# Macaron block: output projection and gated network on pairs of tiles, one-operation sine, a keys-only tile, new orders

### Which function is being tuned?

```python
def attn_layer(x, Wqkv, qs, ksc, Wo):              # x (1, n, 128), 16 heads of 64
    q, k, v = split(x @ Wqkv)
    q, k = l2norm(q) * qs, l2norm(k) * ksc
    q = q * cos * scale + rotate_half(q) * sin * scale
    k = k * cos / scale + rotate_half(k) * sin / scale
    out = local_attention(q, k, v)                 # windows of 32, each with the one before
    return out @ Wo
def ffn_layer(x, g, bln, W1, b1, W2, b2):
    a, gate = split(layernorm(x) * g + bln) @ W1 + b1   # 341 wide each
    return a * gelu(gate) @ W2 + b2
def macaron_half(x):                               # DEPTH = 6
    for i in range(6):
        x = attn_layer(shift_tokens(x), ...) + x
        x = ffn_layer(shift_tokens(x), ...) + x
    return x
x = x + 0.5 * macaron_half(layernorm(x))
x = x + causal_attention(layernorm(x)) @ Wproj     # one head of 128
x = x + 0.5 * macaron_half(layernorm(x))           # the same weights
```

### What was edited?

In block 0 the tiles go through the pipeline in pairs. The q, k, v and attention operations stay one tile wide; output projection, layer norm and gated network work on a unit of two tiles, 256 columns wide (in block 1 a unit stays one tile). The hidden columns of a pair fill a bank each for gate and up, and a third bank for the last chunk of both. Each half of the sine, two VectorE operations of 256, becomes one operation of 512 that reads its halves in reverse. In block 1's third layer the first of the four tiles computes only keys and values. The lists of steps and the bank tables of all engines are new; the weights of the causal attention's keys and queries share space with the gate and are loaded at the end of block 0. The diff is cut to its core; the other lists of steps change in the same way.

```diff
+UNIT = 2
...
+        oT = sb("oT", [P, PAIRS, UNIT * TILE])
+
+
+        fxc = sb("fxc", [P, UNIT * TILE])
+        fxsq = sb("fxsq", [P, UNIT * TILE])
+        fxn = fxsq
+        gate = sb("gate", [P, 3, UNIT * TILE])
+        hid = sb("hid", [P, 3, UNIT * TILE])
+
+        awq = gate[:, 0:2, 0:P]
         wvp = sb("wvp", [P, P])
-        awvt, awproj = gate[:, 0, :], gate[:, 1, :]
-        on2 = fxh
+        awvt, awproj = gate[:, 0, 0:P], gate[:, 1, 0:P]
+        on2 = fxn[:, 0:P]
...
-        STAGES = 11
-        LAYER_STAGES = 4
...
+        BANKS = [[Banks(qk=[2, 6, 5, 7], v=[4, 0], q=[4, 4], k=[3, 2], s=[3, 4], p=[1, 4], o=[7, 1], y=7, mean=0, var=5, spread=4, gate=0, up=3, down=4, rest=2),
+                  Banks(qk=[5, 1, 5, 6], v=[6, 1], q=[2, 6], k=[7, 2], s=[7, 3], p=[5, 1], o=[0, 6], y=0, mean=5, var=2, spread=2, gate=7, up=1, down=0, rest=3)],
...
+        KEYS_ONLY = {(DEPTH + DEPTH // 2 - 1, TILES - QT)}
+
+        class Unit:
+            def __init__(self, L, n, tiles, t, size, bank):
+                self.L, self.n, self.t, self.bank = L, n, t, bank
+                self.first, self.last = t == tiles[0], t + size - 1 == tiles[-1]
+                self.tiles, self.width = [], size * TILE
+                self.cols = slice(t * TILE, (t + size) * TILE)
+                first = n % UNIT * TILE if size == 1 else 0
+                self.half = slice(first, first + self.width)
...
+                        if (L, t) in KEYS_ONLY:
+                            unit = None
+                        elif blk == 1 or t % UNIT == 0:
+                            size = 1 if blk else UNIT
+                            with_unit = [i for i in tiles if (L, i) not in KEYS_ONLY]
+                            unit = Unit(L, u, with_unit, t, size, BANKS[blk][(j + size - 1) % len(BANKS[blk])])
...
+            units = [[now[t + i] for i in range(UNIT)] for now in of_layer[:DEPTH] for t in range(0, TILES, UNIT)]
...
+        def hidden_part(f, up, k, n):
+            bank, place = (f.bank.gate, f.bank.up)[up], k
+            if len(f.tiles) == UNIT and k == 2:
+                bank, place = f.bank.rest, up
+            return banks[bank][0:n, place * f.width:(place + 1) * f.width]
+
...
+        FOR_KEYS = ("round_x", "rest_of_x", "tables", "floor_sums", "refine", "log_sums", "first_guess",
+                    "transpose_k", "place_k", "halo", "project_v", "place_v", "carry_v", "next_trig")
+
+        def needed(tile, op, *part):
+            if not tile.keys_only or op.__name__ in FOR_KEYS:
+                return True
+            by_chunk = ("project_qk", "squares", "cosine", "sine", "sum_squares", "rotate", "normalise_qk")
+            return op.__name__ in by_chunk and part[0] >= HALVES
+
...
-            def project_out(d):
+            def project_out(a):
+                d = a.unit
                 if d.first:
                     pe.wait_ge(ld_o[d.L % 2], (d.L // 2 + 1) * 16)
-                done(pe, ot_done, d)
+                done(pe, ot_done, d.tiles[-1])
                 bank = take_bank(pe, d.bank.y, (y_done, d.n + 2))
                 for pr in range(PAIRS):
-                    last = nc.tensor.matmul(bank[:, 0:TILE], wo[:, d.L % 2, pr, :], oT[:, pr, :],
+                    last = nc.tensor.matmul(bank[:, 0:d.width], wo[:, d.L % 2, pr, :], oT[:, pr, 0:d.width],
                                             start=(pr == 0), stop=(pr == PAIRS - 1))
                 last.then_inc(wo_done, 1)
...
+            def ffn_in(f, up):
                 for k, (off, n) in enumerate(HCH):
-                    last = nc.tensor.matmul(bank[0:n, k * TILE:(k + 1) * TILE],
-                                            w1[:, f.L % 2, first_col + off:first_col + off + n], fxn[:, :],
-                                            start=True, stop=True, skip_group_check=True)
+                    first = off + (0 if up else HIDDEN)
+                    last = nc.tensor.matmul(hidden_part(f, up, k, n), w1[:, f.L % 2, first:first + n],
+                                            fxn[:, f.half], start=True, stop=True, skip_group_check=True)
                 return last
-            def ffn_gate(f):
+            def ffn_gate(a):
+                f = a.unit
                 if f.first:
                     pe.wait_ge(ld_ffn[f.L % 2], (f.L // 2 + 1) * 64)
                 done(pe, xn_done, f)
-                ffn_in(f, HIDDEN, take_bank(pe, f.bank.gate, (gelu_done, f.n + 2))).then_inc(gate_done, 1)
-
-            def ffn_up(f):
+                take_bank(pe, f.bank.gate, (gelu_done, f.n + 2))
+                if len(f.tiles) == UNIT:
+                    take_bank(pe, f.bank.rest, (hid_done, f.n + 2))
+                ffn_in(f, 0).then_inc(gate_done, 1)
+
+            def ffn_up(a):
+                f = a.unit
                 if f.first:
                     pe.wait_ge(ld_ffn[f.L % 2], (f.L // 2 + 1) * 64)
                 done(pe, xn_done, f)
-                ffn_in(f, 0, take_bank(pe, f.bank.up, (hid_done, f.n + 2))).then_inc(up_done, 1)
...
             def full_step(s, at):
-                if s == 4:
+                if s == 2:
                     values_and_out(pe)
-                run(at[5], scores, 0)
-                run(at[5], transpose_q, 1)
-                run(at[8], ffn_down)
-                run(at[7], variance)
-                if final(at[7]):
+                run(at[4][1], project_v, 1)
+                run(at[4][1], project_v, 0)
+                run(at[2][0], project_qk, 3)
+                run(at[4][1], transpose_p, 1)
+                run(at[3][0], scores, 1)
+                run(at[4][1], transpose_p, 0)
+                if final(at[4][1]):
+                    seam_means(pe, 0)
+                run(at[3][1], transpose_q, 0)
+                run(at[2][1], project_qk, 1)
+                run(at[3][1], transpose_q, 1)
+                run(at[2][1], project_qk, 0)
+                run(at[3][1], transpose_k, 0)
+                run(at[5][1], variance)
+                if final(at[5][1]):
                     seam_means(pe, 2)
-                run(at[3], project_qk, 0)
-                run(at[5], transpose_k, 1)
-                run(at[6], transpose_p, 1)
-                run(at[3], project_qk, 2)
-                run(at[6], transpose_p, 0)
-                if final(at[6]):
-                    seam_means(pe, 0)
-                run(at[7], spread)
-                if final(at[7]):
+                run(at[4][1], p_times_v)
+                if final(at[4][1]):
+                    seam_means(pe, 1)
+                run(at[3][1], scores, 0)
+                run(at[3][1], transpose_k, 1)
+                run(at[3][0], project_v, 0)
+                run(at[3][0], project_v, 1)
+                run(at[2][1], project_qk, 3)
+                run(at[3][1], scores, 1)
+                run(at[5][1], spread)
+                if final(at[5][1]):
                     seam_variance(pe, 1)
-                run(at[5], scores, 1)
-                run(at[3], project_qk, 1)
-                run(at[3], project_qk, 3)
-                run(at[7], ffn_gate)
-                run(at[6], p_times_v)
-                if final(at[6]):
-                    seam_means(pe, 1)
-                run(at[5], project_v, 0)
-                run(at[7], ffn_up)
-                if final(at[7]):
+                run(at[2][1], project_qk, 2)
+                run(at[3][0], transpose_p, 0)
+                run(at[3][0], transpose_p, 1)
+                run(at[4][1], project_out)
+                run(at[5][1], ffn_gate)
+                run(at[2][0], transpose_q, 1)
+                run(at[5][1], ffn_up)
+                if final(at[5][1]):
                     seam_variance(pe, 2)
-                run(at[4], transpose_q, 0)
-                run(at[6], project_out)
-                run(at[4], transpose_k, 0)
-                run(at[5], project_v, 1)
-                run(at[6], mean)
-                if final(at[6]):
+                run(at[6][1], ffn_down)
+                run(at[4][1], mean)
+                if final(at[4][1]):
                     seam_variance(pe, 0)
+                run(at[1][0], project_qk, 1)
+                run(at[1][0], project_qk, 0)
+                run(at[2][0], transpose_q, 0)
+                run(at[2][0], transpose_k, 0)
+                run(at[1][0], project_qk, 2)
+                run(at[3][0], p_times_v)
+                run(at[2][0], scores, 0)
+                run(at[2][0], transpose_k, 1)
...
             def place_o(d):
                 done(act, pv_done, d)
-                before(act, wo_done, d)
+                before(act, wo_done, d.unit)
                 for wl in range(2):
                     last = nc.scalar.activation(
-                        oT[:, :, :].rearrange("p j (u w q) -> p j u w q", u=2, w=2)[:, :, :, wl, :],
+                        oT[:, :, d.place].rearrange("p j (u w q) -> p j u w q", u=2, w=2)[:, :, :, wl, :],
```

(180 more changed lines are left out.)

1078 lines of the change are left out of this document (522 added, 556 removed).

### What does the profiler show before the change?

The page is one execution under the profiler, slowest core; times in us unless marked ns, Lnnn a source line. Parts: engine busy times, 40 slices in busy tenths (PEclk is TensorE's granted clock), DMA queues, the critical chain, the costliest instruction groups (busy, mean ns, idle before and its releaser), DMA issues. The chain is left out here.

```text
span 2078.9 us, 88244 instructions; the slowest of 8 cores (2069.0 to 2078.9 us)
## 1 busy us (share of the span) xinstructions
PE 1971.1 (95%) x32727; PEld 1690.1 (81%) x32727; DVE 1782.1 (86%) x4317; ACT 1670.3 (80%) x3210; POOL 1730.2 (83%) x2192
## 2 busy tenths in 40 slices
PE   4999999999999999999999999999999789987887
PEld 3788888888888888888888888888886567776776
DVE  6899899999999999999999999999984679777874
ACT  1799888988989988898898998888884368776774
POOL 4999888998889988899988998899971489877863
PEclk7999999999999999999999999999999999999998
DMA  6111212112121121211212112211211021121111
GB/s 169 38 41 44 73 49 58 44 51 71 41 70 42 44 75 45 62 43 50 72 41 71 41 43 81 55 46 42 73 41 29 1 61 54 43 81 58 49 47 27
DMA packets 69065, 112.51 MB, mean 54 GB/s; under 512 B 9914, under 2 KB 39362, under 8 KB 66979
## 3 DMA queue, kind: packets, MB, share of 16 engines
q1 hardware_dynamic: 68644, 106.86, 18.1%
HBM read 46.93 MB, written 0.13 MB: 23 GB/s over the span
## 5 line engine op out<-in xcount | busy, mean ns | idle before, releaser
L1221 POOL TENSOR_TENSOR qk<-raw,scratch 128x512 f32<-128x512 f32 x468 | 599.8, 1282 | 59.9 <-PE bank L347 42.4
L1260 POOL TENSOR_TENSOR qk<-qk,inv 128x512 f32<-128x512 f32 x468 | 480.0, 1048 | 0.2 <-POOL inv L1248 0.2
L628 ACT ACTIVATE scratch<-bank 128x512 f32<-128x512 f32 x468 | 268.0, 595 | 168.4 <-PE bank L337 152.4
L335 PE MATMUL bank<-w_hi,x_hi 128*128 128x512 f32 x702 | 336.0, 479 | 21.6 <-issue 7.5
L919 DVE TENSOR_TENSOR scratch<-bank,tab 128x256 f32<-128x256 f32 x936 | 345.2, 410 | 2.9 <-issue 0.6
L928 DVE TENSOR_REDUCE sums<-scratch 128x8 f32<-128x512 f32 x468 | 315.4, 676 | 15.9 <-ACT scratch L628 12.3
L909 DVE TENSOR_TENSOR raw<-bank,tab 128x512 f32<-128x512 f32 x468 | 317.0, 679 | 0.4 <-ACT scratch L628 0.3
L1266 POOL TENSOR_TENSOR scratch<-scratch,rinv 128x512 f32<-128x512 f32 x234 | 243.1, 1043 | 76.3 <-DVE rinv L951 47.2
L617 ACT ACT_TABLE_LOAD x230 | 295.1, 1283 | 6.6 <-issue 2.5
L347 PE MATMUL bank<-identf,qk 128*128 128x128 f32 x1872 | 285.7, 278 | 10.2 <-POOL qk L1260 5.2
L336 PE MATMUL bank<-w_lo,x_hi 128*128 128x512 f32 x702 | 283.0, 403 | 0.0
(11 more groups left out here) (163 smaller groups left out, 3665.8 us busy)
## 6 DMA issues: line engine op xcount, KB each, us to landing
v_area<-v_area SPq DMA_DIRECT2D x234, 192.0 KB, 3.3
wraw<-w_qkv_dram SPq DMA_DIRECT2D x12, 1536.0 KB, 8.2
v_area<-v_area SPq DMA_DIRECT2D x105, 128.0 KB, 2.3
trig_sb<-trig_dram SPq DMA_DIRECT2D x96, 128.0 KB, 3.3
wo<-w_o_dram SPq DMA_DIRECT2D x12, 512.0 KB, 4.6
w<-w_dram SPq DMA_DIRECT2D x12, 341.0 KB
w<-w_dram SPq DMA_DIRECT2D x12, 128.0 KB
xm<-x_t_dram SPq DMA_DIRECT2D x1, 1024.0 KB, 5.7
```

Source lines behind the costliest of these rows:

```text
L335: nc.tensor.matmul(out[:, :], hi, w_part(w_hi, a.L, k), start=True, stop=False)
L1221: nc.gpsimd.tensor_tensor(qk[:, i, :], cosp[:, i, :], sinp[:, i, :], ALU.add).then_inc(rope_done[i], 1)
L1260: nc.gpsimd.tensor_tensor(heads(qk[:, i, :]), heads(qk[:, i, :]), per_head(rnorm[:, i, :]), ALU.mult).then_inc(norm_done[i], 1)
```

### How fast was the old version?

| what | value |
|---|---|
| median of 3 runs | 2081.47 us (2081.19 to 2146.61) |
| the profiled execution | 2080.67 us, span 2078.9 us |
| busy share PE, DVE, ACT, POOL | 95%, 86%, 80%, 83% |
| block 0, seam, block 1 | to about 1560 us, to about 1690 us, to the end |
| first projection matmul (512 columns) behind scores, and the next | 0.34 us, 0.23 us from start to start |
| ACT_TABLE_LOAD | 230 in all, 1283 ns each |
| 1700 to 2060 us: waits of TensorE behind DMA of v_area / behind the VectorE subtraction L940 | 8.6 us / 6.9 us |

### What was predicted before the run?

TensorE alone was taken to set block 0's pace, with block 1 looser. The sum was 2081 - 19 - 9 - 10 + 3 = 2046 us, 8 times in 10 between 1995 and 2080.

### What happened to the run time?

Slower: a run takes 1.3% more time than it did.

The changed kernel took 2105.3, 2107.3 and 2111.6 us against 2081.2 and 2081.5 us for the kernel before; the ratio is 1.0128 (95% interval 1.0092 to 1.0165). The change made the kernel slower by 1.3%, where 1.7% faster was forecast. The profiled execution has a span of 2104.8 us.

A forecast was written before the change was run, and what follows sets the result against it.

The forecast's parts named there:

- less switching on TensorE in block 0: Block 0: pairs and the new order recover about 0.2 us a tile on TensorE, 96 x 0.2 = 19 us saved.
- the keys-only tile: Block 1: computing only keys and values removes somewhat over half of one tile's work, about 9 us saved.
- smaller waits in block 1: Block 1: lighter VectorE and ScalarE with new orders close some 10 us of about 40 us idle in 360.
- the longer fill and the seam: Filling a pipeline in pairs and loading weights later at the seam between blocks give back about 3 us.
- an outside case: Block 0: TensorE waits on whole pairs, 0.5 us a tile, ending near 2095 us; chance of slower 0.05.
- The rival that wide matmuls are cheap: Block 0: mostly fixed matmul cost, 256 columns near 0.17 us, about 80 us more saved; over 2% faster, chance 0.38.
- Relief of engines that do not bound: Block 0: one-operation sine (about 0.56 us a tile), wider VectorE operations and half the GELU table loads relieve non-bounding engines.

### Why was the prediction wrong?

The forecast was 2046 us, from 2081: -19 us for less switching on TensorE in block 0, -9 for the keys-only tile, -10 for smaller waits in block 1, and +3 for the longer fill and the seam. The measured change is +26 us. Three terms failed: the ends of block 0, the waits in its steady steps, and the waits of block 1.

**The main cause of the slowdown, and the first term that failed: the ends of block 0, about +25 us where +3 was forecast.** A pipeline that steps by pairs keeps two tiles at every stage, and its first and last steps are twice as coarse. The prediction gave the ends one number without a row; it never laid out the last pair's chain. With two layers in place of six in both kernels, a third of the tiles, block 0 was still 29.4 us longer than before (541.8 to 571.2 us), against 39.4 us with six layers (1548.1 to 1587.5). The difference of the two comparisons is what steady steps cost, 10.0 us for 64 tiles or 15 us for all 96, and leaves 24 us that are paid once; in the mean of all eight cores it is 26 us. Marks on TensorE show where. The stretch from the first projection to the layer norm's mean of the second tile went from 62.1 to 78.7 us, the one from the last such mean to the causal attention from 12.6 to 28.6 us, and with two layers both grew by nearly the same, 17.6 and 16.2 us. By these marks the ends are even 33 us longer. But there are 118 more matmul records ahead of the first of these marks, so some of the 33 us is work that was only moved.

In the fill TensorE is not busy for 19.0 us, where it was 9.3. In the last 28.6 us, the drain, the chain is mean, variance, spread, gate and up, GELU, product, down, each twice as wide, and the other engines have little to do (from 1595 to 1623 us VectorE is busy 12.5 of 28 us, ScalarE 5.4 and GpSimd 3.0):

```profile
1594.85 0.59 PE L477 MATMUL bank<-xB,mean_w 128*128 128x256 f32 x2
...
1623.40 1.91 PE L1905 MATMUL bank<-xT,gate 128*128 128x512 f32 x2
```

These two lines of the changed kernel's timeline of TensorE bound the drain. The later load of the causal attention's weights, the other part of the +3, shows no wait of TensorE there.

**What the forecast had not thought of: TensorE's clock in that drain.** TensorE was busy without a rest from 1585 to 1595 us, then only 2.07 of 4 us up to 1599 us, with waits of 0.2 to 1.3 us, and from there to 1608 us the granted clock was 0.50, the lower level of 1.2 GHz and not 2.4; its mean from 1595 to 1623 us was 0.62. Twelve gate and up records took 5.26 us where they take 2.59 us at full clock. With 34 idle matmuls put into the waits the clock stayed at 1.00 and the drain was 21.6 us long (22.3 in the mean of all cores, against 27.5), so 5 to 7 us of it are the half clock. The Trainium skill, page "TensorE: Matmul & The Clock Gate", section "What's actually happening", says that the throttled state is the default and activity releases it; by that rule, busy waits should hold the clock up, and the trace of the run with idle matmuls agrees (1.00 against 0.62). In the fill the clock hardly differs (0.83 from the first projection to the first pair's mean, 0.85 up to the second tile's mean in the kernel before).

**The second term that failed, and as large a miss: the saving in block 0 was there, and new waits ate it.** The forecast was 0.2 us a tile, 19 us. From two layers to six, TensorE's busy time grew by 15.74 us a tile before (1530.5 less 523.1, by 64) and by 15.56 after, so the work fell by 0.18 us a tile, close to the forecast. But the time in which TensorE was not busy, which fell by 1.2 us before, now grew by 20.3 us, 0.32 us a tile. The steps therefore got slower by 0.16 us a tile, where the sum had them 0.2 faster: it put new waits at nothing. Over 96 tiles that is +15 us where -19 was forecast (+10 by the mean of all cores, +7 by the marks). The prediction had waits only as an outside case, at 0.5 us a tile, on whole pairs and ending near 2095 us. The waits that came are for PSUM banks: 11.2 of 24 us between 300 and 1500 us for one that ScalarE's late copy of v holds, 8.8 us for one that the copy of the probabilities holds; the kernel before has 1.8 us of waits there. Two attempts to take the first away gave no kernel without waits. With bank 0 for the transpose the kernel took 2361 us, as TensorE then waits 142.9 us for VectorE's last addition to leave bank 0, and its clock fell to 0.91. With the scores moved ahead of the transpose, the wait for v fell to 0.8 us, the one for the probabilities rose to 32.9 us, and the kernel took 2138.5 us. What block 0 would take with none of these waits stays open.

**The rival that wide matmuls are cheap was rightly rejected.** The strongest case against the forecast was that 256 columns cost little more than 128, and that ended near 1965 us. In the changed kernel six records of 256 columns lie 1.30 us from the start of the first to the start of what follows (1593.55 to 1594.85 us), and twelve 2.59 us, 0.216 us each, where 128 columns took 0.112. The pitch is the streamed columns, as read. The Trainium skill, page "FP8 and Floating Point Precision", section "TensorE Precision Notes", says that true FP32 takes four passes; an estimate from that, with two records per matmul, 256 columns and one column a cycle at 2.4 GHz, is 0.213 us a record, and the trace agrees with 0.216.

**Relief of engines that do not bound was worth nothing in block 0, as forecast.** VectorE's share fell from 86% to 81%, ScalarE's from 80% to 73%, with 122 table loads in place of 230. With the sine put back in two operations the kernel took 2105.2 and 2110.8 us, the same as with one (2105.3 to 2111.6). The table loads were not tested by themselves.

**Block 1: right in direction, but not by the way that was forecast.** From its first projection to the end it went from 439.6 to 425.5 us, -14.1 us, against -19. The forecast was -9 for the work of the keys-only tile and -10 for smaller waits. Measured, TensorE's busy time fell by 12.0 us (373.5 to 361.5), and the time in which it was not busy by 2.1 us (66.2 to 64.0). So the new orders closed almost none of the waits. The prediction took block 1 as 360 us long with some 40 us unused; by TensorE's marks it is 439.6 us with 66. The keys-only tile and the new orders were not separated. With two layers, where the keys-only tile is there as well, block 1 took 159.0 us before and 158.6 after, so its gain is not a constant 9 us.

The sum by the comparison of depths: +24 once at the ends, +15 in the steps, -14 in block 1, +25 us. By marks it is +16.6 +6.9 +16.0 +0.4 -14.1 = +25.8 us, and the spans differ by 25.9.

### What carries over to other kernels?

When a pipeline is made coarser, count its two ends by themselves, with the last unit's chain of dependent operations written out: here about 25 us paid once against 17 us of work saved over 96 tiles, and that saving was more than lost in new waits. Cutting both kernels to a third of their depth is a cheap way to tell a cost of the ends from a cost of every step: the difference between the two depths gives the step, and what it leaves is paid once. Marks inside the pipeline can't do this alone, since a changed order puts other work ahead of them. And on a schedule with fixed lists and eight banks, an engine that is 99.7% busy has nothing to hide a wait behind, so less work on it is only a gain if no bank comes free later.

### What was not expected of the hardware?

The granted clock fell to the lower level after 4 us in which TensorE was busy 2.07 us, in waits of at most 1.3 us, and straight behind 10 us without a rest; twelve useful matmul records then took 5.26 us in place of 2.59. In the same drain, 34 idle matmuls over the last three steps, 20 of them in this stretch, kept the clock at 1.00 and shortened the stretch by 5 to 7 us. A pair of 256-column fp32 operations on VectorE (2 x 410 ns) took 142 ns more than one of 512 columns that reads its halves in reverse (678 ns), and the reversed read cost nothing against the cosine's plain one (675 ns).
